# Graph attention on one core: blank sums by ScalarE in pieces, the second set's short sort steps moved behind the first sort, and the second set's chunks prepared three ahead

### What is the reference?

```python
# x: 12500 x 128; src, dst: 212,500 edges (both directions of 100,000 and 12,500 loops)
messages = x[dst]                                  # a row of x for each edge
gate = messages @ W_gate.T + b_gate
h = messages @ W_lin.T + b_lin
seg_max = segment_max(gate[:, 0], src)
e = exp(gate[:, 0] - seg_max[src])
attn = e / (segment_sum(e, src) + 1e-16)[src]
pooled = segment_sum(attn[:, None] * h, src)
out = layernorm(x + pooled @ W_out.T + b_out)
```

### What does the change do?

Four things are changed. ScalarE writes the blank `sums` in seven pieces between the last turnings of the first sort, where GpSimd wrote them in one copy. The 42 short steps of the second set's sort, two of which stood behind each stretch of the first sort, now stand behind the whole first sort, at the head of the 104 steps done before round 0 (64 before). The second set's chunks are prepared three rounds ahead of their use and not two, with three sets of small buffers; the place for these comes from one key buffer `k3` in place of two, and from `expo` and `end_max` that share the tiles of `run_max` and `run_max2`. Chunk 0 is prepared four steps before the first sort ends.

```diff
-SORT_AHEAD = 64
-FILL = 2
+SORT_AHEAD = 104
+PREPS = 3
+ROW_SETS = 5
+BLANKS = 7
...
 def prepared_in(r):
-    if r + 2 < FIRST_CHUNK[1] + 2:
+    if r + 2 < FIRST_CHUNK[1] + PREPS:
         return r + 2
     h, n = set_of_round(r)
-    c = FIRST_CHUNK[h] + n + 2
+    c = FIRST_CHUNK[h] + n + PREPS
     return c if h == 1 and c < CHUNKS else None
...
 def sort_orders():
...
-    for steps in stretches(0):
-        ahead += steps + short[:FILL]
-        short = short[FILL:]
+    ahead += [step for steps in stretches(0) for step in steps]
     late = short + [step for steps in stretches(1) for step in steps]
...
-        k3 = [sb(f"k3_{k}", [T, 3, P], I32) for k in range(2)]
+        k3 = sb("k3", [T, 3, P], I32)
...
-        expo, end_max = sb("expo", [T, P]), sb("end_max", [T, P])
+        expo, end_max = run_max, run_max2
...
             def load_chunk(c):
                 h, n = set_of_chunk(c)
-                if c >= 2:
-                    sp.wait_ge(k3_used, c - 1)
+                if c >= 1:
+                    sp.wait_ge(k3_used, c)
...
             load_chunk(0)
-            load_chunk(1)
             store_keys(0, 1)
             sp.wait_ge(part_stored[0][1], 16)
             for g in range(3):
                 load_x(g, tail_in[0])
-            for c in range(2, FIRST_CHUNK[1]):
+            for c in range(1, FIRST_CHUNK[1]):
                 load_chunk(c)
...
             pool.wait_ge(table_stored, 16)
-            pool.wait_ge(blank_row_ready, 2)
-            pool.tensor_copy(sums.rearrange("p (b w) -> p b w", w=ROW),
-                             blank_row[:, :].unsqueeze(1).to_broadcast([P, BLOCKS, ROW])).then_inc(sums_blank, 1)
-            pool.wait_ge(sums_blank, 1)
+            pool.wait_ge(sums_blank, BLANKS)
...
-            act.wait_ge(blank_loaded, 16)
-            act.activation(blank_row[:, 1:WIDTH], blank_row[:, 1:WIDTH], ACT.Copy, scale=TINY).then_inc(blank_row_ready, 1)
+                if table_upto(n) == len(BATCHES) and table_upto(n - 1) < len(BATCHES):
+                    act.wait_ge(blank_loaded, 16)
+                    act.activation(blank_row[:, 1:WIDTH], blank_row[:, 1:WIDTH], ACT.Copy, scale=TINY).then_inc(blank_row_ready, 1)
+                    act.wait_ge(blank_row_ready, 2)
+                    blank_from = n + 1
+                if table_upto(n) == len(BATCHES) and blank_from <= n < blank_from + BLANKS:
+                    many = BLOCKS // BLANKS
+                    at = (n - blank_from) * many * ROW
+                    act.activation(sums[:, at:at + many * ROW].rearrange("p (b w) -> p b w", w=ROW),
+                                   blank_row[:, :].unsqueeze(1).to_broadcast([P, many, ROW]), ACT.Copy).then_inc(sums_blank, 1)
...
             def choose_rows(r):
...
-                for k in range(WINDOW):
-                    last = pe.matmul(rows_ps, lhsT=row_f[k][:, :], rhs=chosen[r % 2][:, k, :], start=k == 0, stop=k == WINDOW - 1)
+                h, n = set_of_round(r)
+                for m in range(n - WINDOW + 1, n + 1):
+                    last = pe.matmul(rows_ps, lhsT=row_f[(FIRST_CHUNK[h] + m) % ROW_SETS][:, :], rhs=chosen[r % 2][:, m % WINDOW, :],
+                                     start=m == n - WINDOW + 1, stop=m == n)
...
             for n, step in enumerate(first_order):
                 if n == 8:
                     build_keys(1)
+                if n == len(first_order) - 4:
+                    prepare(0, 0)
+                    find_ended(0)
                 sort_step(*step)
             assert done[0] == [all_steps, all_steps]
-            prepare(0, 0)
-            find_ended(0)
             place_slots(0)
             prepare(1, 1)
-            dve.wait_ge(sums_blank, 1)
+            dve.wait_ge(sums_blank, BLANKS)
```

More of the change, by code:

```diff
@@ L305, in graph_attention @@
         prev_place_i, block_i = sb("prev_place_i", [T, 1], I32), sb("block_i", [T, 2], I32)
-        dst_f, tile_ends = sb("dst_f", [T, P]), [sb(f"tile_ends{k}", [T, 2]) for k in range(2)]
-        row_f = [sb(f"row_f{k}", [T, P]) for k in range(WINDOW)]
+        dst_f, tile_ends = sb("dst_f", [T, P]), [sb(f"tile_ends{k}", [T, 2]) for k in range(PREPS)]
+        row_f = [sb(f"row_f{k}", [T, P]) for k in range(ROW_SETS)]
         drop_x = [sb(f"drop_x{k}", [T, P]) for k in range(WINDOW)]
-        prev_place = [sb(f"prev_place{k}", [T, 1]) for k in range(2)]
+        prev_place = [sb(f"prev_place{k}", [T, 1]) for k in range(PREPS)]
         ends = sb("ends", [T, 2, WINDOW])
@@ L321, in graph_attention @@
         pe_at = [sb(f"pe_at{k}", [1, T], I32) for k in range(2)]
[L322 to L325, removed]
+        pen = [sb(f"pen{k}", [T, 2, P]) for k in range(PREPS)]
+        pen_tile = [sb(f"pen_tile{k}", [T, P]) for k in range(PREPS)]
+        goes_on = [sb(f"goes_on{k}", [T, 1]) for k in range(PREPS)]
+        gather_at = [sb(f"gather_at{k}", [P, T], I32) for k in range(PREPS)]
         drops = [sb(f"drops{k}", [P, T]) for k in range(2)]
-        tile_pen = [sb(f"tile_pen{k}", [1, T]) for k in range(2)]
+        tile_pen = [sb(f"tile_pen{k}", [1, T]) for k in range(PREPS)]
         run_max, run_max2, seg_max = sb("run_max", [T, P]), sb("run_max2", [T, P]), sb("seg_max", [T, P])
@@ L396, in graph_attention @@
         rows_chosen, places_ready, drops_chosen, drops_ready = sem("rows_chosen"), sem("places_ready"), sem("drops_chosen"), sem("drops_ready")
-        k3_loaded = [sem(f"k3_loaded{k}") for k in range(2)]
+        k3_loaded = sem("k3_loaded")
         k3_used = sem("k3_used")
@@ L472, in load_chunk @@
                 h, n = set_of_chunk(c)
-                if c >= 2:
-                    sp.wait_ge(k3_used, c - 1)
+                if c >= 1:
+                    sp.wait_ge(k3_used, c)
                 for shift in range(3):
                     at = KEY_AT[h] - 1 + n * T * P + shift
-                    sp.dma_start(k3[c % 2][:, shift, :], skeys[at:at + T * P].rearrange("(t n) -> t n", n=P)).then_inc(k3_loaded[c % 2], 16)
+                    sp.dma_start(k3[:, shift, :], skeys[at:at + T * P].rearrange("(t n) -> t n", n=P)).then_inc(k3_loaded, 16)
             store_keys(0, 0)
@@ L564, in _ @@
                     pool.indirect_dma_start(out=chunk_rows[c % RING][:, t, :], out_offset=None, in_=table[:, :],
-                                            in_offset=bass.IndirectOffsetOnAxis(ap=gather_at[c % 2][:, t:t + 1], axis=0)
+                                            in_offset=bass.IndirectOffsetOnAxis(ap=gather_at[c % PREPS][:, t:t + 1], axis=0)
                                             ).then_inc(rows_gathered[c % RING], 16)
@@ L628, in _ @@
                     build_table(b)
-            act.wait_ge(blank_loaded, 16)
-            act.activation(blank_row[:, 1:WIDTH], blank_row[:, 1:WIDTH], ACT.Copy, scale=TINY).then_inc(blank_row_ready, 1)
+                if table_upto(n) == len(BATCHES) and table_upto(n - 1) < len(BATCHES):
[8 more added lines that the diff above has]
+                                   blank_row[:, :].unsqueeze(1).to_broadcast([P, many, ROW]), ACT.Copy).then_inc(sums_blank, 1)
             def copy_prep(c):
                 act.wait_ge(prep_turned, c + 1)
-                act.activation(gather_at[c % 2][:, :], prep_ps, ACT.Copy)
-                act.activation(tile_pen[c % 2][:, :], tile_pen_ps, ACT.Copy)
+                act.activation(gather_at[c % PREPS][:, :], prep_ps, ACT.Copy)
+                act.activation(tile_pen[c % PREPS][:, :], tile_pen_ps, ACT.Copy)
                 act.drain().then_inc(prep_copied, 1)
@@ L786, in turn_prep @@
                 pe.transpose(prep_ps, dst_f[:, :], ident[0:T, 0:T])
-                pe.transpose(tile_pen_ps, pen_tile[c % 2][:, P - 1:P], ident[0:T, 0:T]).then_inc(prep_turned, 1)
+                pe.transpose(tile_pen_ps, pen_tile[c % PREPS][:, P - 1:P], ident[0:T, 0:T]).then_inc(prep_turned, 1)
             def sum_ended(r):
@@ L905, in _ @@
             dve.tensor_scalar(ident[:, :], iota_row[:, :], part_idx[:, 0:1], None, ALU.is_equal)
+            for k in range(ROW_SETS):
+                dve.memset(row_f[k][:, :], 0.0)
             for k in range(WINDOW):
-                dve.memset(row_f[k][:, :], 0.0)
                 dve.memset(drop_x[k][:, :], 0.0)
@@ L939, in prepare @@
             def prepare(c, chosen_rounds):
-                k3c, par = k3[c % 2], c % 2
+                k3c, par = k3, c % PREPS
                 h, n = set_of_chunk(c)
-                dve.wait_ge(k3_loaded[par], 48 * (c // 2 + 1))
+                dve.wait_ge(k3_loaded, 48 * (c + 1))
                 own = k3c[:, 1, :]
@@ L955, in prepare @@
                 dve.tensor_copy(dst_f[:, :], dst_r[:, :])
-                dve.tensor_copy(row_f[n % WINDOW][:, :], row_r[:, :])
+                dve.tensor_copy(row_f[c % ROW_SETS][:, :], row_r[:, :])
                 dve.tensor_copy(prev_place[par][:, :], prev_place_i[:, :])
@@ L975, in find_ended @@
                 else:
-                    dve.tensor_copy(here, tile_ends[chunk_of(r) % 2][:, :])
```

(10 more changed lines are left out.)

### What does the profiler show before the change?

How to read it: one execution, slowest core, us unless ns; L and a number is a source line. 1 busy time by engine, 2 the same in 40 slices (tenths; PEclk the granted TensorE clock), 3 DMA queues, 4 the chain that set the end, 5 groups by cost and what they waited for, 6 DMA issues and landing times.

```text
span 3862.7 us, 29156 instructions
## 1 busy us (share of the span) xinstructions
PE 1239.2 (32%) x5733; PEld 1081.7 (28%) x5733; DVE 1716.5 (44%) x6933; ACT 655.4 (17%) x2151; POOL 1655.9 (43%) x1715
## 2 busy tenths in 40 slices
PE   6312323433223333253332233222332233222450
PEld 4212222323222232252322232222331223222450
DVE  9973444454444443253433234233332334333578
ACT  3101111211111121102211121111211111111214
POOL 1055544444445334513455434554355534554204
PEclk8555555555555556565555556555555555555665
DMA  2121111111111111111111111111111111111132
GB/s 87 68 50 38 36 35 31 29 31 33 36 35 37 29 34 36 37 68 41 30 38 38 37 29 34 37 38 33 29 37 38 38 30 32 38 39 34 40 96 67
DMA packets 92093, 156.61 MB, mean 41 GB/s; under 512 B 29177, under 2 KB 61285, under 8 KB 91415
## 3 DMA queue, kind: packets, MB, share of 16 engines
q0 software_dynamic: 53152, 110.66, 13.3%
q1 hardware_dynamic: 38040, 43.90, 3.3%
q10 hardware_dynamic: 732, 0.20, 0.0%
HBM read 134.36 MB, written 20.28 MB: 40 GB/s over the span
## 4 chain that ended last, share of the span: by engine, by line
another core or an unknown queue 38%; DVE 34%; PE 13%; issue 10%; DVEq 4%; ACT 1%; POOL 0%; ACTq 0%; POOLq 0%
DVE nodes_sb L1139 14%; PE bank L852 7%; DVE spread L1134 4%; DVE late_keys L1031 2%; PE bank L833 2%; DVE first_keys L1031 2%; PE bank L822 2%; DVE first_keys L1030 2%; DVE late_keys L1030 2%; DVEq L1128 1%; DVE shift L1256 1%; PE bank L795 1%; PE bank L805 1%; DVE ring L1238 0%
## 5 line engine op out<-in xcount | busy, mean ns | idle before, releaser
L564 POOL DMA_INDIRECT ring<-node_table,gather_at x1661 | 1581.4, 952 | 1816.1 <-ACTq L637 1322.3
L1134 DVE TENSOR_SCALAR spread<-iota_row,places 128x128 f32<-128x128 f32 x1856 | 539.0, 291 | 1302.0 <-remote 863.2
L852 PE MATMUL bank<-ring,spread 128*128 x3712 | 792.3, 389 | 428.4 <-DVE nodes_sb L1139 288.2
L852 PEld LDWEIGHTS bank<-ring,spread 128*128 128x128 f32 x3712 | 707.8, 288 | 504.8 <-issue 504.1
L1139 DVE SCALAR_TENSOR_TENSOR nodes_sb<-nodes_sb,drops,bank 128x130 f32 x1856 | 647.2, 349 | 8.1 <-issue 6.2
L651 ACT ACTIVATE ring<-ring,weights 128x129 f32<-128x129 f32 x1664 | 496.6, 392 | 3.3
L795 PE MATMUL bank<-ended,ones 40*128 40x40 f32 x376 | 89.1, 410 | 1166.3 <-DVE ended L984 583.8
L795 PEld LDWEIGHTS bank<-ended,ones 40*128 40x128 f32 x376 | 83.6, 325 | 1177.3 <-issue 1177.3
L669 ACT ACTIVATE weights<-bank 128x40 f32<-128x40 f32 x42 | 8.5, 203 | 2057.6 <-PE bank L816 2030.0
L1104 DVE TENSOR_TENSOR_SCAN run_max<-pen,bank 40x128 f32<-40x128 f32 x42 | 17.3, 412 | 556.8 <-remote 536.8
L805 PE MATMUL bank<-ident,run_max 40*1 40x40 f32 x42 | 9.3, 222 | 477.1 <-DVEq L1105 471.8
(11 more groups left out here) (162 smaller groups left out, 1065.0 us busy)
## 6 DMA issues: line engine op xcount, KB each, us to landing
ring<-node_table,gather_at POOLq DMA_INDIRECT x1661
ring<-kept_sums SPq DMA_DIRECT2D x14, 455.0 KB, 5.6
node_table<-ring SPq DMA_DIRECT2D x1, 6347.7 KB
nodes_sb<-in_x SPq DMA_DIRECT2D x10, 625.0 KB
kept_sums<-nodes_sb SPq DMA_DIRECT2D x2, 2600.0 KB, 7.9
ring<-in_x SPq DMA_DIRECT2D x10, 448.0 KB, 6.1
out<-ring SPq DMA_DIRECT2D x10, 448.0 KB
k<-sorted_keys SPq DMA_DIRECT2D x126, 20.0 KB
```

The lines of the kernel that those rows point to most:

```text
L564: pool.indirect_dma_start(out=chunk_rows[c % RING][:, t, :], out_offset=None, in_=table[:, :], in_offset=bass.IndirectOffsetOnAxis(ap=gath ...
L852: last = pe.matmul(tile_ps(slot), lhsT=spread[:, slot, :], rhs=ring[:, bass.ds(got[slot], ROW)], start=True, stop=True)
L1134: return dve.tensor_scalar(spread[:, slot, :], iota_row[:, :], places[r % 2][:, t:t + 1], None, ALU.is_equal)
```

### How long did it take before?

| what | before |
| --- | --- |
| median of 3 runs | 3857.15 us (3856.24 to 3858.5) |
| the profiled execution's own time | 3864.53 us |
| its span in the trace | 3862.7 us |
| VectorE busy | 1716.5 us (44%) |
| GpSimd busy | 1655.9 us (43%) |
| TensorE matmuls busy | 1239.2 us (32%) |
| ScalarE busy | 655.4 us (17%) |
| GpSimd's copy of the blank sums (L555) | 10.8 us, once |
| first gather, last gather begin at | 231.3 us, 3619.2 us |

### What happened to the run time?

Slower: a run takes 0.93% more time than it did.

The kernel became slower: 3897.35 us (median of 10 runs, 3881.22 to 3905.93) where the kernel before took 3859.76 us beside it (10 runs, 3856.24 to 3864.89), a ratio of 1.0093 with a 95% interval of 1.0075 to 1.0110. The runs also spread more than before, over 25 us in place of 9. The profiled execution took 3898.00 us, its span is 3896.2 us.

The account below looks back on a forecast made before the run. The gathers, plus the serial stretch between them, were taken to set the pace; 3857 less 45 us in the rounds and 10 us at the start gave about 3802 us, range 3740 to 3855.

Parts of the forecast that it names:

- The gathers set the pace, and a round is the gather plus the serial stretch to the next gather's start: Second set, main loop: 40 gathers a chunk, 50 us, plus the serial stretch to the next gather, make the round.
- Those 3.5 us would then lie under the gather: Rounds of chunks 21 to 41: some 3.5 us of the serial stretch fall under the gather, 74 us at most.
- The term of -45 us: Gain counted for chunks 21 to 41 out of 74 us at most, as stalls may fall elsewhere.
- The start gains 10 us: Start: 42 steps leave the first sort but are paid before round 0, and chunk 1's keys load later; 10 us gained.
- the 15 us counted: First sort: 42 moved steps, 28 us of VectorE, filled waits for the turning, so perhaps 15 us come out.
- Chunk 18's gather only moves: Second set: chunk 18's gather only moves to an earlier round; no gain counted.
- the blank sums cost nothing either way: Start: the blank sums were not last, so moving them neither gains nor costs.
- It ends slower if the earlier gathers only stall TensorE and VectorE earlier, with no round shorter: Slower case, with a 30 us wait for chunk 1's keys too: 3880 us; chance of slower 0.13.

### Why was the prediction wrong?

The forecast was 3802 us, 55 us faster, and the kernel became 37.6 us slower.

**The main cause.** In the second set the change lets a gather of 50 us begin some 3 us earlier in the round, ahead of the preparation and not behind it. TensorE and VectorE work freely only at the head of a gather. In the kernel before, VectorE's first long wait for TensorE began 9.0 us after the gather's start (median of 18 gathers), and from there the three waits for TensorE lasted 8, 16 and 17 us (medians), until the last was released at 54.9 us, some 5 us after the gather's last instruction. At the early start the preparation, 3.5 us of VectorE, comes first in these free microseconds. The trace's events of TensorE's batch counter show the price in one round each: before, batches 6 and 7 were counted 4.7 and 7.0 us after the gather's start, after the change 8.2 and 20.5 us. So one batch more falls into the slow stretch, and the softmax's scan, which closed that stretch before, now follows it: it came 59.70 us after the gather's start in place of 54.88. That is 4.8 us lost in each round against 3.3 gained; 1.5 us for each of 21 gathers is 31 us. The kernels that undo one part each ran on a second chip, where the kernel before took 3904.23 us. With the gather alone held back behind the preparation, the kernel took 28.4 us less (3929.00 to 3900.58 us, in both with the sort's steps put back). With the early gather kept and only the preparation moved three batches on, the ratio to the kernel before was 0.9986 (0.9971 to 1.0001), and from gather to gather it took 79.1 us where the same early gather with the preparation first took 81.5.

**"The gathers set the pace, and a round is the gather plus the serial stretch to the next gather's start": right.** From the scan to the next gather it took 24.39 us before and 21.06 after. The 3.5 us that the forecast took from the matmuls' and transposes' times were there: 3.3 us.

**"Those 3.5 us would then lie under the gather": the step that failed.** It took the time under a gather as free for whatever stands there. The trace of before already had what contradicts it: three waits of VectorE for "remote" in a round, of 9, 16 and 17 us in the one shown, behind a free stretch of 9 us, and much the same in the other rounds of the second set. The forecast saw two of TensorE's idle times, 27.6 and 15.0 us, and concluded that little is done under a gather, but not that the order of the work at its head decides how far the round gets. The term of -45 us measured +31.

**"The start gains 10 us": wrong in sign.** The first gather did begin earlier, at 201.4 us and not at 231.3, and by more than the 15 us counted; a part of this is chunk 0, now prepared four steps before the sort's end. The wait for chunk 1's keys came as feared, 10.7 us. But the 42 moved steps were counted at 0.67 us each. That row stands beside a gather too, but only 14 us after the first one's start (245.10 and 231.3 us). Beside the second gather, which began at 285.2 us, the same trace of the kernel before has steps 2.8 us apart:

```profile
289.29 0.43 DVE L1030 TENSOR_TENSOR late_keys<-late_keys 128x256 f32<-128x256 f32 x1 [1.35 <-remote]
...
292.07 0.43 DVE L1030 TENSOR_TENSOR late_keys<-late_keys 128x256 f32<-128x256 f32 x1 [2.03 <-remote]
```

With the change far more of the steps stand there, and beside the second gather a step took 2.8 us. GpSimd was done with two chunks at 304 us and waited 69 us for VectorE to prepare the third. Round 16 began 10.5 us later than before. With the steps put back, beside the held gather, the kernel took 19.8 us less (3920.33 to 3900.58 us). That is a median over an uneven cost: of the ten runs with the steps moved and the gather held, four took 3897.83 to 3902.74 us, no longer than with the steps put back, and six 3917.74 to 3932.25.

**"Chunk 18's gather only moves" and "the blank sums cost nothing either way": right.** Rounds 17 to 19 lost 36 us, and the stretch to round 22 gave 40 back. With the two causes undone and the blank sums, the single key buffer and chunk 18's early gather left in, the kernel was equal to the one before, 0.9991 (0.9978 to 1.0005); each of the three alone was not run.

**"It ends slower if the earlier gathers only stall TensorE and VectorE earlier, with no round shorter": near to it.** The forecast had this at 3880 us, with a wait of 30 us for chunk 1's keys. The rounds did not stay equal but grew, and the start lost by slow steps more than by that wait.

What stays open is why TensorE's results come late under a gather. The counter's events are late, and the matmuls' ends in the trace are modelled, so it is not told apart whether the matmul or its signal is late. For VectorE the trace says more: under the second gather at the start, its own steps ended after their usual two instructions of 0.42 us and were counted 4.8 us behind that end. There the work was done by the record, and its signal was late; whether it is so for TensorE is not shown. The loading of code did not end these waits: in a round of the changed kernel whose gather began at 2658.2 us, with three long waits between 2668 and 2714 us, no packet of the instruction queues began between 2659.3 and 2723.8 us.

### What carries over to other kernels?

A stretch in which another engine moves data is not free time: look in it for the waits that last longer there, and for the part of it where they don't. Where only its first microseconds run at full pace, put the work that others wait for there, and start the transfer behind the work that nobody waits for, or move that work. Price a moved step by what it takes where it will stand, from rows over the whole of that stretch: the one row used here, 0.67 us, stood beside a gather, and rows 45 us later showed 2.8.

### What did the runs show of the hardware that was not expected?

Under an indirect gather of 40 instructions at 1.25 us, VectorE's waits for eight matmuls, 1.2 us in the timeline, lasted some 7 to 20 us. The slow stretch did not begin with the gather but 9.0 us behind its start in the kernel before, and it ended some 5 us after the last instruction of the gather. The Trainium skill (SBUF — State Buffer, Who interferes with whom) says that TensorE waits for no other engine at the SBUF. These runs do not decide on that, as they show the results late and not what made them so. VectorE's count of its own steps came late as well, 4.8 us after a step's recorded end, where one beside the first gather came 0.01 us behind it (225.46 and 225.47).

At the start the same code did not always end the same way. In the profile of the kernel with the late preparation, whose start is the code of the change, VectorE ran its sort steps without a stall, and one gather instruction took 29.42 us where the median is 0.947. GpSimd's timeline and the stretch's busy times (PE, PEld, DVE, ACT, POOL busy us and instructions, granted clock, DMA share, GB/s):

```profile
218.55 29.42 POOL L564 DMA_INDIRECT ring<-node_table,gather_at  x1 [0.30 <-issue]
```

```profile
240.00:280.00 40.00, 8.66 (x32) 5.87 (x32) 37.84 (x109) 4.78 (x8) 32.68 (x25) 0.50 0.15 39
```

In the profile of the change the gathers kept their 1.25 us, and VectorE fell back. The first softmax scan came at 287.8 us in the one and at 347.0 in the other. The two profiles are of different chips, but on the chip of the former the kernel with the gather held, whose start is the same code, had it at 353.1. That may be why the runs of the change spread over 25 us, and those with the gather held fall in two groups; this was not tested. The Trainium skill (SBUF — State Buffer, Who interferes with whom) says that a VectorE instruction with two SBUF inputs contends with a GpSimd instruction that reads SBUF, and that the order of issue decides who blocks. The 29.42 us would fit that, as 86 VectorE instructions began in them, back to back; no run tests it. Side by side both can also keep their pace: from 250 to 256 us of that profile a gather instruction began every 1.34 us and a step every 0.67. And the slow steps of the change do not fit it, 2.8 us in place of 0.67: their instructions kept their 0.42 us, and the wait before them was for a late count.
